# A four-layer graph network on one core: near degrees as TensorE products, rank loops written out, later norms and projections in shared blocks

## What was changed

Near degrees: the additions on GpSimd are gone. TensorE multiplies the one-hots of the destinations with nine one-column selectors, and keeps one row of column sums for each group of 512 columns in one more PSUM bank; at the end 36 one-column products gather the 12 degrees of each place. Pad slots of the list get a destination outside every window first, so that they count nowhere.

Ranks: the two loops over 25 buckets are written out, compare with a constant instead of a column of the iota, and give the scan its start from the column itself, without a copy.

Norms: the steps of a norm are a function that other stages share a block with. It rectifies four windows at a time. In the second layer the score columns are the products of the weights with the attention vectors, 16 more columns of the projection, and rows are stored as they are made; the list of edges is loaded as a late load. In the third layer the turning of rows stands in the block of the norm. In the fourth layer the projection does too, the big loads of terms are late ones, and their ends are cleared beside the norm.

```diff
+def norm_steps(k, ctx, tag, src, dst, relu=True, loads=(), late=(), ahead=None, beside=None):
+    EVEN, ODD, MEAN, DIFF = 1, 4, 0, 3
+    U = PSUM_BANK // P
+    groups = [range(w, min(w + U, W)) for w in range(0, W, U)]
+    stat = k.sb(ctx, f"{tag}_stat", [P, W, 6])
+    root = k.sb(ctx, f"{tag}_root", [P, 2, W])
+    s_v, s_var, s_std, s_ld, s_late, s_out = (k.sem(f"{tag}_{name}") for name in
+                                              ("v", "var", "std", "loaded", "loaded_late", "normed"))
+    of = lambda n: stat[:, :, n]
+    def vector(v):
+        step = Chain(v, s_v)
+        for w in range(W):
+            v.bn_stats(stat[:, w, :], src[:, w, :]).then_inc(s_v, 1)
...
+        if beside is not None:
+            v.wait_ge(s_ld, 16 * len(loads))
+            beside(v, step)
+        v.wait_ge(s_std, 1)
+        step(v.reciprocal(root[:, 0, :], root[:, 1, :]))
+        def clip(g):
+            mine = dst[:, groups[g][0]:groups[g][-1] + 1, :]
+            v.wait_ge(s_v, step.n + groups[g][-1] + 1)
+            v.tensor_scalar(mine, mine, 0.0, None, ALU.max).then_inc(s_out, 1)
+        for g, windows in enumerate(groups):
+            for w in windows:
+                ins = v.tensor_scalar(dst[:, w, :], src[:, w, :], stat[:, w, MEAN:MEAN + 1], root[:, 0, w:w + 1],
+                                      ALU.subtract, ALU.mult)
+                ins.then_inc(s_v if relu or w < windows[-1] else s_out, 1)
+            if relu and g > 0:
+                clip(g - 1)
+        if relu:
+            clip(len(groups) - 1)
+        v.wait_ge(s_out, len(groups))
+    def scalar(act):
+        act.wait_ge(s_var, 1)
+        act.activation(root[:, 1, :], root[:, 0, :], ACT.Sqrt, bias=k.eps[:, 0:1], scale=1.0 / D).then_inc(s_std, 1)
+    def sync(sp):
+        if ahead is not None:
+            ahead(sp)
+        for to, what in loads:
+            sp.dma_start(to, what).then_inc(s_ld, 16)
+        for to, what in late:
+            sp.dma_start(to, what).then_inc(s_late, 16)
+    def loaded(sp):
+        if loads:
+            sp.wait_ge(s_ld, 16 * len(loads))
+        if late:
+            sp.wait_ge(s_late, 16 * len(late))
+    return {"vector": vector, "scalar": scalar, "sync": sync, "loaded": loaded, "normed": s_out,
+            "inputs": (s_ld, 16 * len(loads)), "late": (s_late, 16 * len(late))}
 @own_semaphores
 def layernorm(k, tag, src, dst, relu=True, loads=(), ahead=None):
...
+        norm = norm_steps(k, ctx, tag, src, dst, relu, loads, (), ahead)
+        in_one_block(k, {"sync": norm["sync"], "vector": norm["vector"], "scalar": norm["scalar"]},
+                     {"sync": norm["loaded"]})
@@ -304,17 +328,13 @@
         step(v.tensor_tensor(base[:, :], base[:, :], k.ps[bank + 1][:, 0:buckets], ALU.add))
-        with v.Fori(0, buckets) as b:
+        for b in range(buckets):
             v.wait_ge(s_pick, b + 1)
-            v.tensor_scalar(hit[:, :], key, k.iota[:, bass.ds(b, 1)], None, ALU.is_equal)\
-                .then_inc(s_hit, 1)
+            v.tensor_scalar(hit[:, :], key, float(b), None, ALU.is_equal).then_inc(s_hit, 1)
             v.wait_ge(s_hit, b + 1)
-            v.tensor_copy(count[:, 0:1], base[:, bass.ds(b, 1)]).then_inc(s_rank, 1)
-            v.wait_ge(s_rank, b * 2 + 1)
-            v.tensor_tensor_scan(rank[:, :], one[:, :], hit[:, :], count[:, 0:1],
+            v.tensor_tensor_scan(rank[:, :], one[:, :], hit[:, :], base[:, b:b + 1],
                                  ALU.mult, ALU.add).then_inc(s_rank, 1)
-            v.wait_ge(s_rank, b * 2 + 2)
-            v.nop(nofuse=True)
+            v.wait_ge(s_rank, b + 1)
             v.copy_predicated(posf[:, :], hit[:, :].bitcast(I32), rank[:, :]).then_inc(s_pick, 1)
         v.wait_ge(s_pick, buckets + 1)
         if whole_tiles:
@@ -375,15 +394,12 @@
         v.wait_ge(s_base, 1)
         step(v.tensor_copy(base[:, :], k.ps[7][:, 0:W]))
         v.wait_ge(s_zero, 1)
-        with v.Fori(0, W) as b:
+        for b in range(W):
             v.wait_ge(s_pick, b + 1)
-            v.tensor_scalar(hit, key, k.iota[:, bass.ds(b, 1)], None, ALU.is_equal).then_inc(s_hit, 1)
+            v.tensor_scalar(hit, key, float(b), None, ALU.is_equal).then_inc(s_hit, 1)
             v.wait_ge(s_hit, b + 1)
-            v.tensor_copy(now[:, 0:1], base[:, bass.ds(b, 1)]).then_inc(s_rank, 1)
-            v.wait_ge(s_rank, b * 2 + 1)
-            v.tensor_tensor_scan(rank, within[:, :], hit, now[:, 0:1], ALU.mult, ALU.add).then_inc(s_rank, 1)
-            v.wait_ge(s_rank, b * 2 + 2)
-            v.nop(nofuse=True)
+            v.tensor_tensor_scan(rank, within[:, :], hit, base[:, b:b + 1], ALU.mult, ALU.add).then_inc(s_rank, 1)
+            v.wait_ge(s_rank, b + 1)
             v.copy_predicated(posf, hit.bitcast(I32), rank).then_inc(s_pick, 1)
         v.wait_ge(s_pick, W + 1)
@@ -1429,7 +1445,7 @@
 @own_semaphores
-def project(k, tag, src, weights, cols, keep, store=None):
+def project(k, tag, src, weights, cols, keep, store=None, norm=None):
...
@@ -1451,6 +1467,8 @@
                     .then_inc(s_cp, 1)
         def vector(v):
+            if norm is not None:
+                v.wait_ge(*norm["inputs"])
             for w in range(W):
                 v.wait_ge(s_mm, w + 1)
                 keep(v, w, k.ps[2 + w % K][:, 0:cols]).then_inc(s_kept, 1)
@@ -1460,10 +1478,14 @@
             def transposes(g):
                 if g >= 2:
                     pe.wait_ge(s_cp, g - 1)
+                if norm is not None:
+                    pe.wait_ge(norm["normed"], g + 1)
                 for u, w in enumerate(groups[g]):
                     ins = pe.transpose(k.ps[g % 2][:, u * P:(u + 1) * P], src[:, w, :], k.ident[:, :])
                 ins.then_inc(s_tr, 1)
+            if norm is not None:
+                pe.wait_ge(*norm["inputs"])
             transposes(0)
             for g, windows in enumerate(groups):
                 if g + 1 < len(groups):
@@ -1486,7 +1508,10 @@
         stage = {"scalar": scalar, "vector": vector, "tensor": tensor}
         if store is not None:
             stage["sync"] = sync
-        in_one_block(k, stage)
+        if norm is None:
+            in_one_block(k, stage)
+        else:
+            in_one_block(k, {name: norm[name] for name in ("sync", "vector", "scalar")}, stage, {"sync": norm["loaded"]})
 @own_semaphores
@@ -2177,6 +2202,9 @@
     window = [b for b in range(KD) for _ in range(CAPS[b])]
     banks = [(c, c * PSUM_BANK, min(PSUM_BANK, COLS - c * PSUM_BANK)) for c in range(-(-COLS // PSUM_BANK))]
     B = len(banks)
+    per = PSUM_BANK // P
+    HEAVY_ROWS = S // per
+    ROWS = HEAVY_ROWS + B
     with ExitStack() as ctx:
         heavy = k.sb(ctx, "near_heavy", [P, W, S, RS])
         light = k.sb(ctx, "near_light", [P, T, RS])
@@ -2189,10 +2217,11 @@
         hot_dst = k.sb(ctx, "near_over_dst", [P, OVER, COLS], BF16)
         zero = k.sb(ctx, "near_zero", [1, PSUM_BANK], BF16)
         row = k.sb(ctx, "near_row", [P, 2, COLS])
-        total = k.sb(ctx, "near_total", [P, COLS])
-        s_ld, s_io, s_v, s_hot, s_used, s_over, s_oused, s_sum, s_row, s_add, s_deg = (
+        pick = k.sb(ctx, "near_degree_rows", [P, ROWS, ROWS], BF16)
+        ends = k.sb(ctx, "near_degree_sums", [ROWS, PSUM_BANK])
+        s_ld, s_io, s_v, s_hot, s_used, s_over, s_oused, s_sum, s_row, s_ends, s_deg = (
             k.sem(f"near_{name}") for name in ("list_loaded", "iota", "steps", "hot", "used", "over_hot", "over_used",
-                                               "summed", "row_copied", "added", "degrees"))
+                                               "summed", "row_copied", "degree_sums", "degrees"))
         s_st = [k.sem(f"near_stored{q}") for q in range(2)]
         def over_src(engine, body):
@@ -2209,23 +2238,19 @@
         def gpsimd(pool):
             pool.iota(wide[:, :], [[1, NP]], base=-(NP // 2), channel_multiplier=0,
                       allow_small_or_imprecise_dtypes=True).then_inc(s_io, 1)
-            pool.sem_inc(s_add, 1)
-            pool.memset(total[:, :], 0.0).then_inc(s_add, 1)
-
-            def add(a, q, i):
-                pool.wait_ge(s_row, a * B + 3 * B)
-                pool.wait_ge(s_add, a + 2)
-                pool.nop(nofuse=True)
-                pool.tensor_tensor(total[:, :], total[:, :], row[:, q, :], ALU.add).then_inc(s_add, 1)
-            over_src(pool, add)
         def vector(v):
             step = Chain(v, s_v)
             v.sem_inc(s_used, 2)
             v.sem_inc(s_oused, OVER)
             step(v.memset(zero[:, :], 0.0))
+            step(v.memset(pick[:, :, :], 0.0))
+            for g in range(ROWS):
+                step(v.memset(pick[:, g, g:g + 1], 1.0))
             step(v.tensor_copy(iota[:, :], k.iota[:, :]))
             v.wait_ge(s_ld, 32)
+            for dst, src in ((heavy[:, :, :, 3], heavy[:, :, :, 1]), (light[:, :, 3], light[:, :, 1])):
+                step(v.scalar_tensor_tensor(dst, src, -(PAD_DST + 1) / 2.0, dst, ALU.mult, ALU.max))
```

(106 more changed lines are left out.)

## What the kernel has to compute

```python
h = jnp.maximum(_layernorm(x, axis=-1), 0.0)
x = x + _L0_gnn_ref(h, src, dst)          # uses the counts of edges between every two nodes
...
def _L1_gnn_ref(x, edge_index, W, att_src, att_dst, bias):
    h = (x @ W).reshape(n, H, C)
    a_src = jnp.einsum('nhc,hc->nh', h, att_src)
    a_dst = jnp.einsum('nhc,hc->nh', h, att_dst)
    ...
    e = jax.nn.leaky_relu(a_src[src] + a_dst[dst], NEG_SLOPE)
    m = jax.ops.segment_max(e, dst, num_segments=n)
    ...
def _conv(x, row, col, edge_type, edge_weight, W, b):        # third layer, three rounds
    deg = jax.ops.segment_sum(jnp.ones(col.shape[0], dtype=x.dtype), col, num_segments=N)
    ...
    xw = jnp.einsum('ni,tio->tno', x, W)
    ...
def _L3_gnn_ref(nodes, edges, edge_index, ...):
    q = (nodes @ Wq + bq).reshape(N, HEADS, HEAD_DIM)
    k = (nodes @ Wk + bk).reshape(N, HEADS, HEAD_DIM)
    v = (nodes @ Wv + bv).reshape(N, HEADS, HEAD_DIM)
    scores = jnp.einsum('ehd,ehd->eh', q[src], k[tgt]) / np.sqrt(HEAD_DIM)
    scores = scores + edges @ We + be
    ...
```

## Baseline

| | us |
|---|---|
| median of three runs | 6506.45 (6503.73 to 6511.02) |
| profiled execution | 6499.4 |
| its span | 6497.6 |
| TensorE busy in the span | 4058.9 (62%) |
| VectorE busy | 3276.6 (50%) |
| GpSimd busy | 3459.1 (53%) |
| mean granted TensorE clock (share of full) | 0.757 |

### One profiled run, no edit

How to read it: one execution, slowest core, us unless ns; L and a number is a source line. 1 busy time by engine, 2 the same in 40 slices (tenths; PEclk the granted TensorE clock), 3 DMA queues, 4 the chain that set the end, 5 groups by cost and what they waited for, 6 DMA issues and landing times. The chain is left out here.

```text
span 6497.6 us, 88626 instructions
## 1 busy us (share of the span) xinstructions
PE 4058.9 (62%) x18591; PEld 2758.9 (42%) x18854; DVE 3276.6 (50%) x7059; ACT 793.0 (12%) x2439; POOL 3459.1 (53%) x3349
## 2 busy tenths in 40 slices
PE   6868860002589958788756658888888844444431
PEld 5744430001389934444434544544545433333331
DVE  5876650006988466665567771222221155555556
ACT  1110000000110012222211001010010012222210
POOL 0048887775500057777753005746746537777761
PEclk6569985555589978898878989999989865555555
DMA  4321120001176657777764537776767643333331
GB/s 119 89 66 32 42 52 2 2 2 57 73 265 223 214 147 213 213 213 213 213 181 139 146 113 273 239 242 231 249 219 242 211 117 82 82 82 82 82 87 51
DMA packets 516024, 909.56 MB, mean 140 GB/s; under 512 B 100660, under 2 KB 349737, under 8 KB 476533
## 3 DMA queue, kind: packets, MB, share of 16 engines
q1 hardware_dynamic: 409998, 741.27, 34.9%
q0 software_dynamic: 105824, 165.90, 11.2%
HBM read 680.21 MB, written 226.65 MB: 140 GB/s over the span
## 5 line engine op out<-in xcount | busy, mean ns | idle before, releaser
L2722 POOL DMA_INDIRECT l_gathered<-l_table,l_st x816 | 775.4, 950 | 849.9 <-issue 777.9
L1765 POOL DMA_INDIRECT l_edges_by_src<-l_by_src,l_edges_st x816 | 788.2, 966 | 750.3 <-ACT l_edges_st L1805 501.9
L424 POOL DMA_INDIRECT by_src<-src_rec,src_pos x784 | 873.9, 1115 | 573.2 <-ACT attr_turned L726 334.5
L1765 POOL DMA_INDIRECT l_edges_by_src<-l_q,l_edges_st x816 | 773.3, 948 | 363.6 <-issue 244.7
L2791 PE MATMUL psum<-l_blocks,l_rows 128*128 128x512 f32 (+1 forms) x2016 | 810.7, 562 | 2.3 <-ACT l_rows L2733 2.3
L1844 PE MATMUL psum<-l_rows,l_edges_hot_t 128*128 x1632 | 443.3, 453 | 560.1 <-DVE l_scores L2861 537.1
L1663 PE MATMUL psum<-pair_hot_weight,pair_hot_dst 128*128 128x512 f32 x1200 | 640.0, 675 | 179.4 <-DVE pair_hot_dst L1653 174.2
L2750 DVE TENSOR_SCALAR l_hot<-iota,l_loc,l_weight 128x128 f32<-128x128 f32 x816 | 223.7, 357 | 914.9 <-PE psum L2807 871.6
L1844 PEld LDWEIGHTS psum<-l_rows,l_edges_hot_t 128*128 128x128 f32 x1632 | 379.4, 330 | 628.4 <-issue 628.4
L2791 PEld LDWEIGHTS psum<-l_blocks,l_rows 128*128 128x128 f32 x2016 | 371.7, 198 | 414.9 <-issue 410.1
L2281 PE MATMUL psum<-near_zero 1*128 1x512 bf16 x75 | 31.5, 546 | 683.2 <-DVE near_hot L2243 679.8
(11 more groups left out here) (474 smaller groups left out, 5863.5 us busy)
## 6 DMA issues: line engine op xcount, KB each, us to landing
l_blocks<-pair_blocks SPq DMA_DIRECT2D x216, 1024.0 KB
l_counts<-counts SPq DMA_DIRECT2D x65, 1600.0 KB
pair_blocks<-pair_block SPq DMA_DIRECT2D x75, 1024.0 KB
l_edges_loc<-loc_by_tile SPq DMA_DIRECT2D x416, 128.0 KB, 3.0
l_rows<-l_edges_by_src SPq DMA_DIRECT2D x204, 256.0 KB
l_sum_rows<-l_rows SPq DMA_DIRECT2D x204, 256.0 KB, 2.6
attr_then_counts<-in_edge_attr SPq DMA_DIRECT2D x14, 1568.0 KB
counts<-attr_then_counts SPq DMA_DIRECT2D x13, 1600.0 KB
```

The lines of the kernel that those rows point to most:

```text
L424: pool.indirect_dma_start(table, bass.IndirectOffsetOnAxis(ap=pos[:, e:e + 1], axis=0), rec[:, e, :], None).then_inc(s_out[g % R], 16)
L1765: pool.indirect_dma_start(a[:, r, g, :], None, table_src, bass.IndirectOffsetOnAxis(ap=st[:, r, g:g + 1], axis=0))\
L2722: pool.indirect_dma_start(sent[:, p, g, :], None, by_type, bass.IndirectOffsetOnAxis(ap=st[:, p, g:g + 1], axis=0))\
```

## Timing with the edit

Faster: a run takes 1.8% less time than it did.

The changed kernel takes 6390.53 us (median of four runs, 6387.14 to 6396.73) beside 6506.63 us for the kernel before: a ratio of 0.9819, 95% interval 0.9806 to 0.9831. That is 116 us less. The profiled execution has a span of 6385.3 us, 112.3 us less than before.

The account below looks back on a forecast made before the run. VectorE was taken to limit the near counts, held up by GpSimd's accumulation. Gains 68 + 11 + 18 + 2 + 20 = 119 us, less 5 for new waits: 6506 - 114 = 6392 us; no range, but a slower case of 6525 us.

Parts of the forecast that it names:

- Near counts, 68 us forecast: Near stage: about 68 us less, from dropping the 25 GpSimd accumulations that hold VectorE up, less pad and end costs.
- 77 us of held one-hots: Near counts: gain of 50 x 0.90 = 45 us on builds and 30 x 1.06 = 32 us on small one-hots.
- the end products 16 us: End of the near counts: 36 small products in place of 12, so 5.3 us become 16.
- the 5 us of the last addition: End of the near counts: 5 us of the last accumulation are saved, set against the longer end products.
- The rank loops, 11 us forecast: Loops of 25 buckets: a 154 ns copy and its waits go, some 0.45 us of 4.08 us a bucket; 11 us.
- only the first loop is on the path: Rank loops: only the first loop's 11 us count, by shortening TensorE's wait ahead of the attribute work.
- The second layer, 18 us forecast: Second layer: drops two 3.49 us products and two equal reductions, sends rows during projection, less added copies; 18 us.
- The third layer, 2 us forecast: Third layer: overlapping transposes gains 2 us.
- the fourth, 20 us forecast: Fourth layer: VectorE's 24.4 us wait for the first product, held by big loads now landing beside the projection; 20 us.
- 5 us for new waits: Whole kernel: 5 us of the 119 us sum left for new waits, with no place named.
- TensorE as the limit, the way to slower: Near stage: six to nine more products a source at half clock, 11 us a source, 275 us in all; ends at 6525 us.
- The expected rise of the clock: Near stage: the fuller TensorE was expected to be granted a higher clock than the half clock; no size given.

## Review

### Why the prediction was right

**The main cause.** The time fell because VectorE, which fills the near counts, is no longer held by GpSimd. Its one-hot builds took 3.34 us at the median but up to 6.57 us, and its small one-hots 0.24 us but up to 3.41 us, while GpSimd added a tile of 128x1536. Without the additions the two groups are 76.2 us less busy and the stage 66.8 us shorter, of 112.3 us for the whole span. With the new near counts alone, the rest as before, the kernel took 6444.1 us beside 6511.5 us. With GpSimd additions of the same size put back on a tile that nobody else touches, builds of 5.90 us returned, the stage grew by 59 us and the time was 6453.1 us. With memsets of 2.66 us in their place, which only write, every build stayed below 3.36 us and the time was 6393.7 us.

The holds can be counted in the trace of the kernel before. These are its tile views of the additions and of the small one-hots (duration in ns, least, median and most):

```profile
L2219 POOL TENSOR_TENSOR near_total<-near_total,near_row x25: 3415/4678/9778, 1550.6 to 1800.8; 128x1536 f32<-128x1536 f32 x25
...
L2252 DVE TENSOR_SCALAR near_over_src<-near_iota_wide,near_over x30: 241/242/3412, 1541.7 to 1792.2; - x29, 128x128 f16 x1
```

Of the 50 builds 14 took 6.56 to 6.57 us, of the 30 small one-hots 10 took 3.40 to 3.41 us, and the others were undisturbed: 24 holds of about 3.2 us, one for each addition but the last, which ran when VectorE had no build left. With the additions put back there are again 24, of about 2.5 us. An addition that nothing held took 3.42 us in the one kernel and 2.74 us in the other, so each addition cost VectorE nearly its own length.

**How the hold looks in a trace.** A stretch of the timeline of the kernel before (start, us, engine, line):

```profile
1614.25 6.61 DVE L2243 TENSOR_TENSOR near_hot<-near_at,near_iota 128x3072 bf16<-128x3072 bf16 x2
1614.53 9.61 POOL L2219 TENSOR_TENSOR near_total<-near_total,near_row 128x1536 f32<-128x1536 f32 x1 [12.04 <-ACT near_row L2269]
...
1620.79 3.41 DVE L2252 TENSOR_SCALAR near_over_src<-near_iota_wide,near_over  x1
```

GpSimd's addition starts during a pair of undisturbed builds and stands for their 6.3 us; the small one-hot behind them, 0.24 us long by itself, then takes 3.41 us, and both end within 0.1 us of each other (1614.53 + 9.61 and 1620.79 + 3.41 us). The addition waits for the end of both builds and the one-hot for the end of the addition, and neither shows it as idle time: both rows say busy. The Trainium skill, page "SBUF — State Buffer", section "Who interferes with whom", has the rule: VectorE and GpSimd share one pair of ports as an exclusive lock, an operation of VectorE with two inputs in SBUF contends with an operation of GpSimd that reads but not with one that only writes, and `tensor_scalar` can enter a mode that takes both ports and contends with GpSimd whatever that does. The additions and the memsets agree with it: builds were held by additions alone, and small one-hots, each a `tensor_scalar`, by additions and by the one memset that met them (0.25 us became 2.78 us).

**Near counts, 68 us forecast, 66.8 us measured.** The parts: 77 us of held one-hots against 76.2 us; 2 us for the pads against 2.9 us (1.23 and 1.62 us); the end products 16 us against 14.1 us, where they had been 5.3 us. That makes 64.5 us; the remaining 2 us are put down to what is left of the 5 us of the last addition, for which TensorE had waited. The forecast's own terms (77 - 2 - 11 + 5) make 69 us rather than 68 us.

**The rank loops, 11 us forecast, 12.3 us measured up to the near counts' load.** A bucket takes 3.56 us instead of 4.07 us: the copy of 0.15 us and its wait are gone, and the comparison with a constant takes 569 ns instead of 628 ns, which the forecast did not count. That only the first loop is on the path held: written out alone it brought the first send from 392.3 to 379.6 us, and the second then added 12.4 us to a wait of VectorE for TensorE. TensorE's wait for the counts between the two loops fell from 25.2 to 12.4 us. In timed runs the two loops together gave 7.5 us, with overlapping intervals, so the size of the gain in the whole time is not settled. The stretch from the first send to the near counts' load has the same code in all seven traces and took 1126.0 to 1133.3 us in them, a scatter of more than half the gain.

**The second layer, 18 us forecast, 22.2 us measured.** The two products and reductions of 3.49 us over all rows became one of each on 256 columns:

```profile
L2548 DVE TENSOR_TENSOR l_tmp<-l_w,l_att x1: 426/426/426, 2197.1 to 2197.1; 128x256 f32<-128x256 f32 x1
L2549 DVE TENSOR_REDUCE l_w<-l_tmp x1: 420/420/420, 2197.5 to 2197.5; 128x16 f32<-128x256 f32 x1
```

The added copies, which the forecast took off without sizing them, cost next to nothing: the two copies of a window now come every 0.28 us, 7.4 us in all, where the one of before came every 0.24 us with waits for TensorE between, 8.2 us in all. The store of rows, which had stood alone ahead of the gathers (issued at 2319.8 us, landed 7.9 us later), now runs beside the copies.

**The third layer, 2 us forecast, 0.7 us measured; the fourth, 20 us forecast, 17.1 us.** In the fourth the projection's copies begin at once behind the norm, at 5144.5 us, where the first had waited 22.2 us for its product, which the loads of terms held back; the 24.4 us of the forecast are the waits of all 25. The stores of q and h, which now stand on the queue behind those loads, cost part of it: an issue takes 0.85 us at its median where it took 0.51 us, and the last is issued at 5164.5 us, 2.9 us behind VectorE's last copy, where it had been 0.9 us behind it.

```profile
L1505 SPq DMA_DIRECT2D l_h<-l_turned_kept x7: 694/850/1987, 5148.3 to 5164.5; - x7
```

**What came back.** The forecast left 5 us for new waits and named no place for them. In this pair of traces the remaining stretches came out 6.8 us longer (+1.9, +2.3, +0.9 and +2.2 us, less 0.5 us in the first layer), but most of that cannot be told from scatter. The third layer behind its first gather took 1286.1 us in the trace of before, 1294.6 to 1296.3 us in three kernels with the same code there, and 1288.4 to 1294.1 us in three with the changed norms. The last stretch is the one that repeats: 28.7 to 29.1 us in the four kernels with the norms of before and 31.3 us in the three with the changed ones. VectorE's idle time between the last norm and the block behind it rose from 0.87 to 3.26 us. Why that block starts later was not tried.

```profile
6370.72 1.36 DVE L3013 TENSOR_TENSOR l_y<-l_y,l_vecs 128x1152 f32<-128x1152 f32 x1 [3.26 <-PEq L95]
```

The gains of the three later layers repeat as well: the stretch to the first gather took 57.2 to 58.7 us in the second layer with its code of before and 34.9 to 35.0 us with the new, 70.1 to 72.0 and 69.0 to 69.4 us in the third, 62.6 to 62.9 and 45.3 to 45.6 us in the fourth. No run changed one of them alone.

**How much of the match is luck.** The five parts were forecast at 119 us and measured at 119.1 us, but the two that gave more than forecast (5.5 us together) and the three that gave less (5.4 us) cancel. The allowance of 5 us had no mechanism behind it. The mechanism of the largest part was right and so was its size.

**TensorE as the limit, the way to slower, did not come.** The forecast feared 11 us of TensorE for a source at the half clock, where VectorE needs 7.4 us (185 us over 25 sources). That was high by its own terms: about 147 us over 25 sources and six to nine products of 0.43 us make 8.5 to 9.7 us, which would still have been the limit. The expected rise of the clock came. The granted clock was 0.60 in the loop of before and 0.92 in the new one, and the new 512-column products took 0.38 us:

```profile
L2313 PE MATMUL psum<-near_hot,near_degree_rows x150: 378/379/632, 1536.4 to 1712.6; 128*9 128x512 bf16 x150
```

It is near all the same: TensorE is busy 166 of 191 us, 6.6 us a source. With the same new products but the additions put back, the clock was 0.79 in the longer loop (1532 to 1780 us of its trace), so both the new products and the shorter loop raised it. The Trainium skill, page "TensorE: Matmul & The Clock Gate", section "What's actually happening", says that activity releases the throttle of a clock whose default is the half; the two granted clocks agree.

### What to carry to other kernels

Where VectorE is the limit and GpSimd works beside it, look at the minimum, median and maximum of one instruction and not at its mean or at the waits: two engines that hold each other up both look busy. Work that an otherwise waiting TensorE can do from operands it has already (column sums by one-column selectors into a spare bank) then costs little (here 2.9 us ahead of the loop and 8.8 us at its end), and can even raise its granted clock. Before shortening a loop, ask which engine waits for its end: of two equal loops here, one gave 12 us to the next stage and the other gave it to a wait.

### What the runs showed of the hardware beyond the forecast

- A GpSimd memset of 2.66 us holds no build of two SBUF inputs (25 beside 50 builds, the longest 3.358 us), but a short 16-bit `tensor_scalar` with one tensor input can be held for it (2.78 us instead of 0.25 us, met once).
- An addition of GpSimd that comes during two builds in a row waits for both and holds what VectorE issues next: it stood for 6.3 us in the stretch above. VectorE lost about 3.2 us to each of 24 additions where one that nothing holds takes 3.42 us, and about 2.5 us to each of 24 where it takes 2.74 us.
- 36 products of one column in float32 appear as 72 matmul records and took 14.1 us, 0.39 us a product with 9 rows of weights; the 12 of before, with 128 rows, had taken 5.3 us or 0.44 us each. The granted clock was 0.55 in the one stretch and 0.50 in the other. Few rows of weights saved little here.
